# Image pipeline at both ends: order of the first image's input split, and second buffers for the last image's decay weights

**Profiler page.** How to read it: one execution, slowest core, us unless ns; L and a number is a source line. 1 busy time by engine, 2 the same in 40 slices (tenths; PEclk the granted TensorE clock), 3 DMA queues, 4 the chain that set the end, 5 groups by cost and what they waited for, 6 DMA issues and landing times. The chain is left out here.

```text
span 1848.2 us, 26497 instructions
## 1 busy us (share of the span) xinstructions
PE 1536.4 (83%) x9898; PEld 1012.5 (55%) x9898; DVE 1511.5 (82%) x2085; ACT 997.9 (54%) x1221; POOL 38.1 (2%) x36
## 2 busy tenths in 40 slices
PE   2999988989888988989888988999889898977145
PEld 1975774467644665467644775456744676432011
DVE  6333588987989888988889889897889779888896
ACT  2222454756556654665546654665547565456465
POOL 5000000000000000000000000000000000000000
PEclk9999999999999999999999998999989998987556
DMA  4203021222022120220212120220212120100001
GB/s 112 77 22 101 27 53 36 58 64 78 10 54 76 28 70 24 66 69 22 60 39 78 46 71 9 72 76 10 69 36 58 30 61 10 33 18 17 0 0 34
DMA packets 41074, 86.50 MB, mean 47 GB/s; under 512 B 11856, under 2 KB 18800, under 8 KB 38640
## 3 DMA queue, kind: packets, MB, share of 16 engines
q1 hardware_dynamic: 40944, 84.77, 16.8%
HBM read 36.22 MB, written 12.58 MB: 26 GB/s over the span
## 5 line engine op out<-in xcount | busy, mean ns | idle before, releaser
L659 PE MATMUL banks<-wq_a,x_a 128*128 128x192 f16 (+1 forms) x2376 | 425.7, 250 | 30.9 <-DMA x_c<-low 13.8
L659 PE MATMUL banks<-wq_b,x_b 128*128 128x192 f16 (+1 forms) x2376 | 425.6, 250 | 0.0
L917 ACT ACTIVATE qkT<-banks,pix_mask 128x192 f32<-128x192 f32 (+1 forms) x264 | 108.9, 416 | 389.4 <-PE banks L659 377.1
L659 PEld LDWEIGHTS banks<-wq_a,x_a 128*128 128x128 f16 (+1 forms) x2376 | 239.2, 101 | 62.7 <-issue 52.5
L659 PEld LDWEIGHTS banks<-wq_b,x_b 128*128 128x128 f16 (+1 forms) x2376 | 237.5, 100 | 31.6 <-issue 30.9
L1368 DVE TENSOR_TENSOR_SCAN q_run<-ax,q_run,bx 96x512 f32<-96x512 f32 x128 | 157.2, 1268 | 104.4 <-ACT ax L1021 101.6
L659 PE MATMUL banks<-v_a,a_a 128*96 128x512 f16 x576 | 223.5, 388 | 0.1
L659 PE MATMUL banks<-v_b,a_b 128*96 128x512 f16 x576 | 222.4, 386 | 0.0
L651 PE MATMUL banks<-xs,kvr_scaled 96*96 96x512 f32 x256 | 132.7, 647 | 38.4 <-ACT kv L907 37.8
L1404 DVE TENSOR_TENSOR_SCAN o_run<-cols,o_run,kv 96x512 f32<-96x512 f32 x128 | 157.2, 1268 | 2.3
L1015 ACT ACTIVATE bx<-dk,cols 96x1024 f32<-96x1024 f32 x64 | 73.4, 1146 | 156.8 <-DVE dk L1412 126.5
(11 more groups left out here) (182 smaller groups left out, 2593.4 us busy)
## 6 DMA issues: line engine op xcount, KB each, us to landing
xst<-x SPq DMA_DIRECT2D x56, 384.0 KB, 3.7
xs<-x SPq DMA_DIRECT2D x15, 768.0 KB, 6.7
x_b<-x_a SPq DMA_DIRECT2D x32, 195.0 KB, 2.5
x_c<-low SPq DMA_DIRECT2D x96, 65.0 KB, 2.1
out<-xs SPq DMA_DIRECT2D x8, 768.0 KB, 4.3
out<-xs SPq DMA_DIRECT2D x14, 384.0 KB, 4.0
v_b<-v_a SPq DMA_DIRECT2D x16, 195.0 KB, 2.5
v_c<-low SPq DMA_DIRECT2D x48, 65.0 KB, 2.0
```

What stands on the lines that cost most here:

```text
L659: mm = pe.matmul(dst, stationary, moving, start=(i == 0), stop=(i == n - 1))
L917: act.activation(qkT[0:m, i % QRING, :], QBANK[RING_BANK["q", i]][0:m, 0:QK], ACT.Copy, scale=pix_mask[0:m, i:i + 1]).then_inc(qk_evac, 1)
```

**Timings so far.**

| | before |
|---|---|
| median of 3 runs | 1850.0 us (1849.77 to 1850.64) |
| the profiled execution's own time | 1850.29 us |
| span of its profile | 1848.2 us |
| TensorE matmul busy | 1536.4 us (83%) |
| VectorE busy | 1511.5 us (82%) |
| ScalarE busy | 997.9 us (54%) |
| 40 to 50 us: TensorE busy, granted clock | 4.51 us, 0.55 |
| 50 to 80 us: TensorE busy | 30.00 us |
| 1720 to 1760 us: VectorE busy, TensorE busy | 32.13 us, 3.70 us |

**Task.**

```python
x = x + L0(_gn(x), ...)        # q, k, v = split(dwconv3x3(conv1x1(x))); attention over channels
x = x + L1(_gn(x), ...)        # below

def step(carry, kv_t):         # wkv_scan, once forward and once backward in time
    p, q, o = carry
    kt, vt = kv_t
    no = jnp.maximum(o, u + kt)
    A = jnp.exp(o - no)
    Bw = jnp.exp(u + kt - no)
    y = (A * p + Bw * vt) / (A * q + Bw)
    no2 = jnp.maximum(w + o, kt)
    A2 = jnp.exp(w + o - no2)
    B2 = jnp.exp(kt - no2)
    return ((A2 * p + B2 * vt, A2 * q + B2, no2), y)
...
h = jax.nn.sigmoid(r) * x_bi   # then layer norm over channels, then einsum with Wo
```

**Change tried.** At the start, the first image's batches 1 to 3 of the split move into the step: ScalarE evacuates q/k chunk 0, splits batch 1, evacuates chunk 1, splits batch 2, evacuates chunk 2, splits batch 3. VectorE's halves and its last preparations move into the same slots, and GpSimd clears the v images only after all four batches are split, where it began once the low part of the q/k weights was ready. At the end, in `ALONE`, odd pairs keep `ax`, `bx`, `ex` in `ax2`, `bx2` (in the buffer that x was streamed through) and `ex2` (in the ring of q/k chunks); ScalarE's exponentials come one slot earlier and wait for the numerator of the pair two before, not of the pair just before.

```diff
--- before.py
+++ after.py
@@ -91,7 +91,7 @@
 BESIDE = {'pairs': [9, 18, 24, 30, 36, 44, 51, 60], 'max': 0, 'diff': 1, 'exp': 2, 'scan': 4, 'weigh': 5, 'sums': 6, 'den': 5, 'num': 6, 'y': 8, 'r': 8, 'sigmoid': 9, 'gate': 11, 'centre': 12, 'square': 12, 'var': 13, 'rstd': 14, 'norm': 15, 'wo': 16, 'last': 17}
 
 
-ALONE = dict(pairs=[7, 13, 19, 25, 31, 37, 43, 49], max=0, diff=0, exp=2, scan=5, weigh=5, sums=8, den=6, num=8, y=9, r=5,
+ALONE = dict(pairs=[7, 13, 19, 25, 31, 37, 43, 49], max=0, diff=0, exp=1, scan=5, weigh=5, sums=8, den=6, num=8, y=9, r=5,
              sigmoid=7, gate=10, centre=10, square=11, var=12, rstd=13, norm=13, wo=14, last=16)
 
 
@@ -259,6 +259,8 @@
         dk, bx, ax, ex, rden, gate, hbuf, sq = (
             sb(n, [C, 2 * CHUNK]) for n in ("dk", "bx", "ax", "ex", "rden", "gate", "hbuf", "sq"))
         y_kept = sb("y_kept", [C, NCH, CHUNK])
+        ax2, bx2 = xst[:, 0:2 * CHUNK], xst[:, 2 * CHUNK:4 * CHUNK]
+        ex2 = qkT[0:C].rearrange("p n c -> p (n c)")[:, 0:2 * CHUNK]
 
         banks = [ctx.enter_context(nc.psum_tensor(f"banks{i}", [128, 2 * 512], F32)) for i in range(4)]
         bank = [banks[i // 2][:, i % 2 * 512:(i % 2 + 1) * 512] for i in range(8)]
@@ -347,6 +349,10 @@
         def proj_of(times, which):
 
             return (LONE_K, LONE_V)[which] if times is ALONE else PROJ
+
+        def weights_of(times, j):
+
+            return (ax2, bx2, ex2) if times is ALONE and j % 2 else (ax[:], bx[:], ex[:])
 
         def places(b, j):
             return [(chunk_of(j, d) + HALF * b.parity) % NCH for d in range(2)]
@@ -1009,18 +1015,24 @@
                     act.activation(rden[:], rden[:], ACT.Exp, scale=-1.0).then_inc(r_ready, 1)
                 j = at(slot, times, "exp")
                 if j is not None:
+                    a_t, b_t, e_t = weights_of(times, j)
                     act.wait_ge(d_ready, unit(b, j) + 1)
-                    if j or before(b):
+                    if times is ALONE and j == 1:
+                        act.wait_ge(stats_done[0], NCH * B)
+                        act.wait_ge(gram, NQ * B)
+                    elif times is ALONE and j:
+                        act.wait_ge(num_ready, unit(b, j) - 1)
+                    elif j or before(b):
                         act.wait_ge(num_ready, unit(b, j))
-                    act.activation(bx[:], dk[:], ACT.Relu, bias=rw, scale=-1.0)
-                    act.activation(ax[:], dk[:], ACT.Relu, bias=decay).then_inc(excess, 1)
+                    act.activation(b_t, dk[:], ACT.Relu, bias=rw, scale=-1.0)
+                    act.activation(a_t, dk[:], ACT.Relu, bias=decay).then_inc(excess, 1)
                     if times is not ALONE:
-                        act.activation(ex[:], dk[:], ACT.Exp, bias=uc).then_inc(bonus_ready, 1)
+                        act.activation(e_t, dk[:], ACT.Exp, bias=uc).then_inc(bonus_ready, 1)
                     act.wait_ge(excess, unit(b, j) + 1)
-                    act.activation(bx[:], bx[:], ACT.Exp, scale=-1.0)
-                    act.activation(ax[:], ax[:], ACT.Exp, scale=-1.0).then_inc(exps, 1)
+                    act.activation(b_t, b_t, ACT.Exp, scale=-1.0)
+                    act.activation(a_t, a_t, ACT.Exp, scale=-1.0).then_inc(exps, 1)
                     if times is ALONE:
-                        act.activation(ex[:], dk[:], ACT.Exp, bias=uc).then_inc(bonus_ready, 1)
+                        act.activation(e_t, dk[:], ACT.Exp, bias=uc).then_inc(bonus_ready, 1)
 
             def step(b0, b1, b2, bn):
                 times = BESIDE if b0 is not None else ALONE
@@ -1028,6 +1040,10 @@
                     if b0 is not None:
                         if slot < QSLOTS:
                             evacuate_qk(b0, slot)
+                        if not before(b0) and 1 <= slot + 1 < X_BATCHES:
+                            split_x(b0, slot + 1)
+                            if slot + 2 == X_BATCHES:
+                                act.wait_ge(su_dve, TAPS_DVE)
                         attention(b0, slot)
                     if b1 is not None:
                         for m in range(NCH):
@@ -1043,9 +1059,8 @@
                                 split_x(bn, k)
 
             act.wait_ge(zeroed, 4)
-            for k in range(X_BATCHES):
-                split_x(FIRST[0], k)
-            act.wait_ge(su_dve, TAPS_DVE)
+            split_x(FIRST[0], 0)
+            act.wait_ge(su_dve, LOW_DVE)
             step(FIRST[0], None, None, FIRST[1])
             act.wait_ge(su_dve, SETUP_DVE)
             step(FIRST[1], FIRST[0], None, FIRST[2])
@@ -1086,7 +1101,7 @@
 
             pool.wait_ge(su_pool, 1)
             rstd(0, FIRST[0])
-            pool.wait_ge(su_dve, LOW_DVE)
+            pool.wait_ge(x_split, X_BATCHES)
             for im in (v_a, v_b, v_c):
                 pool.memset(im[:], 0.0).then_inc(zeroed, 1)
             step(FIRST[0], None, None, FIRST[1])
@@ -1364,30 +1379,34 @@
                         dve.tensor_copy(starts(p_run), ends(p_run)).then_inc(pq_carry, 1)
                     dve.wait_ge(exps, unit(b, j) + 1)
                     dve.wait_ge(pq_carry, unit(b, j) + 1)
+                    a_t, b_t, _ = weights_of(times, j)
                     for d in range(2):
-                        dve.tensor_tensor_scan(after_t(q_run, d), direction(ax, d), direction(bx, d), start(q_run, d), ALU.mult,
+                        dve.tensor_tensor_scan(after_t(q_run, d), direction(a_t, d), direction(b_t, d), start(q_run, d), ALU.mult,
                                                ALU.add).then_inc(q_ready, 1)
                 j = at(slot, times, "weigh")
                 if j is not None:
+                    a_t, b_t, e_t = weights_of(times, j)
                     dve.wait_ge(kv_evac, NCH * b + min(2 * j + 2, NCH))
                     dve.wait_ge(q_ready, 2 * unit(b, j) + 2)
                     dve.wait_ge(bonus_ready, unit(b, j) + 1)
-                    dve.tensor_tensor(halves(bx[:]), halves(bx[:]), kpair(b, 1, j), ALU.mult).then_inc(bv_ready, 1)
-                    dve.scalar_tensor_tensor(out=before_t(q_run), in0=halves(ex[:]), scalar=W_MAX, in1=before_t(q_run),
+                    dve.tensor_tensor(halves(b_t), halves(b_t), kpair(b, 1, j), ALU.mult).then_inc(bv_ready, 1)
+                    dve.scalar_tensor_tensor(out=before_t(q_run), in0=halves(e_t), scalar=W_MAX, in1=before_t(q_run),
                                              op0=ALU.min, op1=ALU.add).then_inc(den_ready, 1)
-                    dve.scalar_tensor_tensor(out=halves(ex[:]), in0=halves(ex[:]), scalar=W_MAX, in1=kpair(b, 1, j),
+                    dve.scalar_tensor_tensor(out=halves(e_t), in0=halves(e_t), scalar=W_MAX, in1=kpair(b, 1, j),
                                              op0=ALU.min, op1=ALU.mult).then_inc(ev_ready, 1)
                 j = at(slot, times, "sums")
                 if j is not None:
+                    a_t, b_t, _ = weights_of(times, j)
                     dve.wait_ge(bv_ready, unit(b, j) + 1)
                     for d in range(2):
-                        dve.tensor_tensor_scan(after_t(p_run, d), direction(ax, d), direction(bx, d), start(p_run, d), ALU.mult,
+                        dve.tensor_tensor_scan(after_t(p_run, d), direction(a_t, d), direction(b_t, d), start(p_run, d), ALU.mult,
                                                ALU.add).then_inc(p_ready, 1)
                 j = at(slot, times, "num")
                 if j is not None:
+                    e_t = weights_of(times, j)[2]
                     dve.wait_ge(p_ready, 2 * unit(b, j) + 2)
                     dve.wait_ge(ev_ready, unit(b, j) + 1)
-                    dve.tensor_tensor(before_t(p_run), halves(ex[:]), before_t(p_run), ALU.add).then_inc(num_ready, 1)
+                    dve.tensor_tensor(before_t(p_run), halves(e_t), before_t(p_run), ALU.add).then_inc(num_ready, 1)
                 j = at(slot, times, "max")
                 if j is not None:
                     dve.wait_ge(kv_evac, NCH * b + min(2 * j + 1, NCH))
@@ -1414,6 +1433,10 @@
             def step(b0, b1, b2, bn):
                 times = BESIDE if b0 is not None else ALONE
                 for slot in slots_of(b0, times):
+                    if b0 is not None and not before(b0) and slot + 1 < X_BATCHES:
+                        split_x(b0, slot + 1)
+                        if slot + 2 == X_BATCHES:
+                            last_preparations()
                     if b1 is not None:
                         if slot == GN2["stats"]:
                             channel_stats(1, b1)
@@ -1479,18 +1502,18 @@
             link(dve.tensor_copy(wv_a[0:C], wv32))
             link(dve.tensor_tensor(wv_b[0:C], wv32, wv_a[0:C], ALU.subtract))
             link(dve.tensor_scalar(dws, dws, rinv[:, 1:2], VSCALE, ALU.mult, ALU.mult))
-            for k in range(1, X_BATCHES):
-                split_x(FIRST[0], k)
-            dve.wait_ge(su_act, 1)
-            dve.tensor_scalar(rw, decay, -1.0, None, ALU.mult)
```

(20 more changed lines are left out.)

**Forecast.** ScalarE's order was taken to bound the start, VectorE to set the pace at the end. Gains of 8.5 us and 8.9 us sum to 17.4, from 1850.0 to 1832.6; predicted 1833 us, range 1829 to 1842.

**After the run.** New time over old: 0.9911, so faster.

| | before | after |
|---|---|---|
| median | 1849.89 us (1849.77 to 1850.64, 4 runs) | 1834.09 us (1833.83 to 1834.73, 4 runs) |
| ratio to before | | 0.9911, 95% interval 0.9896 to 0.9926 |
| the profiled execution's span | 1848.2 us | 1832.8 us |
| TensorE busy, 36 to 50 us | 4.98 us of 14 | 11.48 us of 14 |
| its granted clock there | 0.63 | 1.00 |

A forecast was written before the change was run, and what follows sets the result against it.

The forecast's parts named there:

- Start, the size: First image: ScalarE's copy of the first v product moves from 54.21 us to near 46, 8.5 us gained and kept.
- Start, the cause: First image: ScalarE's order holds TensorE idle 9.02 us; splits late from VectorE's 10.37 us multiply during GpSimd's clearing.
- Start, the moved clearing: First image: GpSimd's 11 us of clearing moves to 45.5 to 56.5 us, where VectorE has slack before its taps.
- way to a slower kernel: Clearing blocks VectorE 11 us or more, ScalarE and TensorE wait, sigmoid adds 2 us: about 1856 us; slower: 2%.
- Tail, the mechanism: Last image: two buffer sets hide exponentials (4.2 us) behind 5.2 us of scans and products, removing 8.5 us.
- Tail, one term: Last image, pairs 0 and 1: gain about nothing, pair 0's exponentials now standing before the previous image's sigmoid.
- 8.9 forecast: Last image's whole gain in us: 8.5 from pairs 2, 3 and 4, plus 0.4 at pair 5.

**Why the prediction was right in its time, and where its steps were wrong.**

The forecast was 1833 us, 17.4 us of gain; measured were 1834.1 us and 15.8, of which the span of the profile shows 15.4. The main cause of the gain is at the start: TensorE no longer stands 9.02 us for the evacuation of the first q/k chunk, which brings everything behind it 8.3 to 8.6 us forward. The rest comes at the end: in the last image's recurrence VectorE no longer stands 2.82 us ahead of each of three denominator scans, since neighbouring pairs no longer share the memory of their decay factors and bonus. That gives 7.8 us, and 7.07 net of what was lost ahead of it and gained behind it. With the start alone the kernel took 1841.1 us and with the tail alone 1844.0, on a chip where the kernel before took 1852.1 (1850.4 to 1853.9); the spans of their profiles are 7.8 and 5.9 us below the 1848.2 of the kernel before, and from the last pair of the image before to the end the tail took 180.2 us against 187.3.

**Start, the size: right.** The prediction followed the new order with the durations of the old trace and had the first v product copied near 46 us; it was at 45.63, and 54.21 before. That the lead would be kept, as TensorE is full from 50 to 80 us, held too: 8.33 us of it are left 1600 us later, and in all eight traces the stretch from that copy to the last pair of the image before takes 1606.7 to 1608.2 us.

**Start, the cause: half right.** The prediction had TensorE held by ScalarE's order, and gave as the reason for the late splits a multiply of VectorE that took 10.37 us beside GpSimd's clearing. It priced the new order and moved the clearing only as a cost; what the moved clearing gives by itself it did not ask. With the old order and only the clearing moved behind the splits, the multiply took 0.27 us, the fourth split left ScalarE at 34.5 us, TensorE had no wait between the first chunk and 46 us, and the first v product was copied at 42.44 us: 11.8 us sooner than before, against 8.6 with the whole change. With the order alone and the clearing in its old place it came 7.7 us sooner (46.51 us). So either part removes the wait. The order does it because ScalarE evacuates in spite of late splits; the clearing does it at the root, as it made the splits late. Once the clearing is moved, the new order costs 3.0 us up to that place: batches 1 to 3 wait for TensorE's first chunk, though ScalarE is idle for 15.0 us before it. Those 3.0 us are read from single traces, which keep them to the end of the span; the timed medians (1840.7 us with the clearing alone, 1841.1 with the whole start) are too coarse to show them. The missed step was one of comparison: the time of the four splits was only computed for the new order, never for the old order without the stretched multiply.

**Start, the moved clearing: right.** It stretches another multiply of VectorE to 10.98 us, from 45.6 to 56.6 us, and VectorE's taps of the 3x3 convolution begin at 59.2 us instead of 58.4. ScalarE takes up their first result only at 73.4 us. The prediction's way to a slower kernel, that ScalarE and TensorE would wait for the taps, did not come true.

**Tail, the mechanism: right, and it is the buffers.** With the memory doubled and the exponentials in their old slot the tail took 177.65 us, 9.6 us less than the 187.25 before; with the earlier slot alone it took 190.62 us and the kernel was slower, ratio 1.0029 (1.0017 to 1.0042), with the 2.82 us waits unchanged. An earlier place in the program does nothing for an instruction that waits for memory.

**Tail, one term: mis-sized.** The prediction saw that the exponentials of pair 0 would stand ahead of the sigmoid of the image before, and put pairs 0 and 1 down as about nothing; only its way to a slower kernel gave the delayed sigmoid 2 us. Pair 0 lost 1.94 us and pair 1 won 0.79 back, a cost of 1.15 us. The gate of the image before then arrives 4.24 us late for VectorE, and the wait of 2.37 us for the exponentials that it replaces does not make up for it. Pair 2 also kept a wait of 0.46 us, and pairs 3 and 4 give 2.7 us each where 2.82 was counted. 8.9 forecast less 1.15, 0.45, 0.2 and 0.15 (pair 5), and 0.17 more behind it, is the 7.1 measured. With the slot left where it was, and the start as before, the tail was 2.5 us shorter.

**The stretched multiply.** VectorE's 96x96 multiply has a single f32 source in SBUF and lasted as long as GpSimd was clearing, while a multiply of one column and a reciprocal of two beside the same clearing took 0.21 and 0.16 us. The Trainium skill, page "SBUF — State Buffer", section "Who interferes with whom", says that `tensor_scalar`, `copy` and `cast` can take both of VectorE's port pairs, one of them shared with GpSimd, that whoever comes second blocks for the whole instruction of the other, and that TensorE and ScalarE never wait on anyone. By that rule the moved clearing should stretch the next such operation of VectorE and leave ScalarE and TensorE alone; the traces agree, with 10.98 us on VectorE and no wait on TensorE from 50 to 100 us. They differ in the length: the multiply lasted three instructions of GpSimd and not one.

Left open: the order of the old kernel with the later clearing, and the doubled buffers with the old slot, were each run alone and not together. An estimate from their traces, 42.4 us to the first v product, 1607 to the last pair of the image before and 177.7 of tail, is a span of 1827 us, against the 1832.8 of the change.

**What to carry to other kernels.**

When an engine waits for another, ask first why the other is late, and compute the old order without that delay before changing the order: here the place of one wait brought the first v product 11.8 us forward alone, and with the reordering on top it was 8.6. An operation of 0.3 us that shows 10 us in a timeline is such a delay, and what another engine does in the same stretch names it. When memory is doubled to let work overlap, try it first with the slots as they are, and look at what else stands in the queue that an earlier slot would push back: here that cost 2.5 us.

**What the runs showed of the hardware that was not expected.**

The blocked multiply did not slip in between GpSimd's operations. The clearing is three instructions that follow each other without a gap, of 3.68, 3.69 and 3.67 us, and the multiply lasted until the end of the third in all eight traces, 10.37 us (begun 0.6 us after the first) or 10.98 us (begun together with the first). In the kernel before:

```profile
29.60 3.69 POOL L1091 MEMSET v_b<- 128x4294 f16 x1
33.22 3.67 POOL L1091 MEMSET v_c<- 96x4294 f16 x1
```

```profile
36.99 0.20 DVE L1479 CAST wv_a<-kv 96x96 f16<-96x96 f32 x1
```

So the price of one such operation was here the whole run of back-to-back instructions on GpSimd, and not only the one that it meets. Whether the copy behind the multiply in the kernel after, which the profile shows as 10.59 us from 45.98, is blocked itself or only stands behind it, the traces do not show.

The other surprise is of the clock: behind the 9 us gap of the kernel before, TensorE's granted clock is 0.50 (1.2 GHz) from 45.5 to 48.8 us, with matmuls of q/k chunk 2 every 0.16 us instead of every 0.08, about 1.3 us for its first 17, and 0.4 us more for the four matmuls ahead of them. Of the 8.6 us by which the start became shorter, 6.5 are less waiting (9.02 less 1.02 and 1.50) and, by this estimate, about 1.7 are the clock. The gaps of 1.02 and 1.50 us of the kernel after did not lower it: the granted clock of 36 to 50 us is 0.63 before and 1.00 after.

```profile
48.48 0.37 PE L659 MATMUL banks<-wq_a,x_a 128*128 128x192 f16 x1
48.63 0.37 PE L659 MATMUL banks<-wq_b,x_b 128*128 128x192 f16 x1
48.80 0.31 PE L659 MATMUL banks<-wq_a,x_a 128*128 128x192 f16 x1
48.95 0.25 PE L659 MATMUL banks<-wq_b,x_b 128*128 128x192 f16 x1
```

The granted clock in the profile does not tell everything, though. In all eight traces the first matmuls of q/k chunk 0, behind a wait of 13.8 us, also come every 0.16 us, where the granted clock reads 1.00; they reach 0.08 us at 35.4 us in the kernel before and at 33.6 us in the kernel after. Why they differ stays open.
